# A gated attention and feed-forward block: the first hidden block of chunks 1 to 4 kept in PSUM and split there

**Profile.** The page is one execution under the profiler, slowest core; times in us unless marked ns, Lnnn a source line. Parts: engine busy times, 40 slices in busy tenths (PEclk is TensorE's granted clock), DMA queues, the critical chain, the costliest instruction groups (busy, mean ns, idle before and its releaser), DMA issues.

```text
span 69.7 us, 1951 instructions
## 1 busy us (share of the span) xinstructions
PE 62.5 (90%) x682; PEld 44.5 (64%) x682; DVE 53.8 (77%) x145; ACT 52.4 (75%) x129; POOL 59.1 (85%) x95
## 2 busy tenths in 40 slices
PE   4999669999997969979989999999999999999940
PEld 4997457767774655619648659568677757447830
DVE  0299562899999999999798598798794783996650
ACT  5103789899997899769798598796998998979000
POOL 5679998989999799999899969979979999679800
PEclk9999999999999999999999999999999999999999
DMA  0999999999999100000000301203004003003044
GB/s 2 269 336 266 361 384 339 345 358 358 338 306 285 37 0 9 0 0 0 0 0 24 136 0 41 109 0 121 29 0 160 0 0 150 0 0 150 0 160 141
DMA packets 8408, 9.09 MB, mean 130 GB/s; under 512 B 720, under 2 KB 5456, under 8 KB 8400
## 3 DMA queue, kind: packets, MB, share of 16 engines
q1 hardware_dynamic: 8400, 8.98, 39.9%
HBM read 6.88 MB, written 2.10 MB: 129 GB/s over the span
## 4 chain that ended last, share of the span: by engine, by line
PE 51%; DVE 28%; POOL 7%; ACT 6%; issue 4%; DVEq 0%; ACTq 0%
PE ps_v L336 14%; DVE x L545 10%; PE ps_x L214 6%; POOL hT_lo L760 5%; PE ps_s L286 5%; PE ps_s L285 5%; DVE bn L567 3%; PE ps_t L281 3%; PE ps_v L286 3%; PE ps_v L285 3%; PE ps_t L229 3%; DVE bn L503 3%; PE ps_s L244 3%; PE ps_x L285 3%; ACT xcT L403 3%
## 5 line engine op out<-in xcount | busy, mean ns | idle before, releaser
L760 POOL TENSOR_TENSOR hT_lo<-hT,hT_hi 128x512 f16<-128x512 f32 x15 | 17.4, 1162 | 2.9 <-ACT hT_hi L443 2.7
L593 DVE SCALAR_TENSOR_TENSOR hT<-ps_s,act_g 128x512 f32<-128x512 f32 x16 | 11.0, 690 | 5.2 <-ACT act_g L434 5.1
L434 ACT ACTIVATE act_g<-ps_v 128x512 f32<-128x512 f32 x16 | 9.5, 598 | 3.1 <-PE ps_v L286 3.1
L411 ACT ACTIVATE probs<-ps_s,negmax,rstd 128x64 f32<-128x64 f32 x32 | 10.4, 410 | 0.5 <-POOL negmax L720 0.5
L739 POOL TENSOR_SCALAR x1n<-x,negmean,rstd 128x128 f32<-128x128 f32 x22 | 9.7, 450 | 0.2
L336 PE MATMUL ps_v<-wd_half,hT_hi 128*128 128x128 f16 x68 | 9.3, 219 | 0.4 <-POOL hT_lo L760 0.3
L443 ACT CAST hT_hi<-hT 128x512 f16<-128x512 f32 x15 | 9.2, 613 | 0.6 <-DVE hT L593 0.6
L336 PE MATMUL ps_v<-wd_half,hT_lo 128*128 128x128 f16 x68 | 9.3, 219 | 0.0
L285 PE MATMUL ps_s<-x1T_hi,wu 128*128 128x512 f16 x24 | 9.1, 379 | 0.0
L286 PE MATMUL ps_s<-x1T_lo,wu 128*128 128x512 f16 x24 | 9.1, 379 | 0.0
L403 ACT ACTIVATE xcT<-ps_t 128x512 f32<-128x512 f32 x8 | 4.9, 610 | 4.9 <-PE ps_t L229 4.9
(11 more groups left out here) (87 smaller groups left out, 146.8 us busy)
## 6 DMA issues: line engine op xcount, KB each, us to landing
x_sb<-in_x SPq DMA_DIRECT2D x8, 256.0 KB, 4.6
keys<-in_keysT SPq DMA_DIRECT2D x8, 256.0 KB, 5.5
values_sb<-in_vals SPq DMA_DIRECT2D x8, 256.0 KB, 7.3
out_y<-y SPq DMA_DIRECT2D x7, 256.0 KB, 2.0
out_y<-y SPq DMA_DIRECT2D x2, 128.0 KB, 1.7
wg_int<-in_w_gate SPq DMA_DIRECT2D x1, 192.0 KB, 7.8
wu_int<-in_w_up SPq DMA_DIRECT2D x1, 192.0 KB, 7.6
wd_int<-in_w_down SPq DMA_DIRECT2D x1, 192.0 KB, 6.0
```

The source lines that it names most:

```text
L411: op = act.activation(probs[:, c % 2, t, :], ps_s[c % 2][:, t * S:(t + 1) * S], ACT.Exp, scale=rstd1[:, i:i + 1], bias=negmax[:, c, t:t + 1])
L434: act.activation(act_g[:, n % 3], ps_g[n % 3], ACT.Silu, scale=GATE_SCALE).then_inc(silu_done, 1)
L593: dve.scalar_tensor_tensor(out=hidden(n), in0=ps_u[n % 2][:], scalar=UP_SHIFT, in1=act_g[:, n % 3], op0=ALU.mult, op1=ALU.mult).then_inc(h ...
L760: pool.tensor_tensor(hT_lo[:, m % 6], hidden(n), hT_hi[:, m % 6], ALU.subtract).then_inc(h_lo_done, 1)
```

**Starting point.**

| what | value |
|---|---|
| median of three runs | 71.95 us |
| the profiled execution | 71.48 us |
| its span in the profile | 69.7 us |
| TensorE (PE) busy | 62.5 us, 90% |
| VectorE (DVE) busy | 53.8 us, 77% |
| ScalarE (ACT) busy | 52.4 us, 75% |
| GpSimd (POOL) busy | 59.1 us, 85% |
| TensorE's share of the chain that ended last | 51% |
| from 45 to 50 us, of 5.00 us: PE, DVE, ACT, POOL busy | 5.00, 4.23, 4.32, 4.43 us |
| mean granted clock of TensorE | 0.998 of full speed |

**Task.**

```python
def attention(query, key, value):            # per sequence: 64 x 128
    scores = einsum('bqd,bkd->bqk', query, key) * d ** (-0.5)
    scores = where(tril, scores, -inf)
    return einsum('bqk,bkd->bqd', softmax(scores), value)

def ffn(x, w_gate, w_up, w_down):            # integers of 8 bits, times 1/127
    gate = einsum('bsd,hd->bsh', x, wg)
    up = einsum('bsd,hd->bsh', x, wu)
    return einsum('bsh,dh->bsd', silu(gate) * up, wd)

x = x + tanh(g_xattn[0]) * attention(layernorm(x), ctx, ctx)   # x, ctx: 64 x 64 x 128, float32
x = x + tanh(g_ffn[0]) * ffn(layernorm(x), w_gate, w_up, w_down)   # hidden width 384
```

**Modification.** In chunks 1 to 4 VectorE writes the first unit's h back over the up product, in its PSUM bank, instead of into a buffer of its own. ScalarE casts the high part from there, VectorE (not GpSimd) subtracts it there, and the down product takes the two float16 parts. The up product two units later waits for that subtraction. Only unit 0 stays whole. The negated mean of x1 is no longer made: GpSimd subtracts the mean itself, and makes the shift that ScalarE's half of the normalisation adds in one instruction per tile, where one served two tiles.

```diff
+ON_POOL = 2
...
-        negmean2 = sb("negmean2", [P, CHUNKS * TILES])
...
 
 
 
-        SPLIT = [n for n in range(UNITS - 1) if n % HID >= 1 or n // HID >= LAST - 2]
+        IN_PSUM = [HID * c for c in (1, 2, 3, 4)]
+        WHOLE = [HID * c for c in range(LAST - 2) if HID * c not in IN_PSUM]
+        SPLIT = [n for n in range(UNITS - 1) if n not in WHOLE]
+        IN_SBUF = [n for n in SPLIT if n not in IN_PSUM]
 
         def is_split(n):
             return n in SPLIT
...
             return SPLIT.index(n)
 
         def hidden(n):
+            if n in IN_PSUM:
+                return ps_u[n % 2][:]
             return hT_whole[:, n // HID % 2] if n % HID == 0 else hT[:, (2 * (n // HID) + n % HID - 1) % 4]
+
+
+        def last_in_buffer(n):
+            for m in range(n - 2 * HID, -1, -2 * HID):
+                if m not in IN_PSUM:
+                    return m
+            return None
 
 
         def down_bank(c, t):
...
                     pe.wait_ge(w_ready, 2)
                 if n < 2:
                     pe.wait_ge(pT_copied, LAST + n)
+                elif n - 2 in IN_PSUM:
+                    pe.wait_ge(low_in_psum_done, IN_PSUM.index(n - 2) + 1)
                 else:
                     pe.wait_ge(h_done, n - 1)
                 twice(ps_u[n % 2][:], wu, c, k).then_inc(up_done, 1)
...
                     pe.wait_ge(wd_ready, 1)
                 if n == 1:
                     pe.wait_ge(wd_half_ready, 1)
-                if is_split(n):
-                    pe.wait_ge(h_lo_done, split_index(n) + 1)
+                if n in IN_PSUM:
+                    pe.wait_ge(low_in_psum_done, IN_PSUM.index(n) + 1)
+                elif n in IN_SBUF:
+                    pe.wait_ge(h_lo_done, IN_SBUF.index(n) + 1)
                 else:
                     pe.wait_ge(h_done, n + 1)
                 if k == 0:
...
             def moments2(c):
                 i = slice(c * TILES, (c + 1) * TILES)
                 act.wait_ge(bn2_done, c + 1)
-                act.activation(vareps2[:, i], mean_m2_2[:, i, 2], ACT.Identity, scale=1.0 / (D * XS * XS), bias=eps[:, 1:2])
-                act.mul(negmean2[:, i], mean_m2_2[:, i, 1], -1.0).then_inc(act_moments2_done, 1)
+                act.activation(vareps2[:, i], mean_m2_2[:, i, 2], ACT.Identity, scale=1.0 / (D * XS * XS), bias=eps[:, 1:2]).then_inc(act_moments2_done, 1)
 
             def normalise2_half(c):
                 act.wait_ge(shift2_done, c - 2)
-                for t in (2, 3):
+                for t in range(ON_POOL, TILES):
                     i = c * TILES + t
                     op = act.activation(x1n[:, c, t, :], x1[:, c, t // 2, :, t % 2], ACT.Identity,
                                         scale=rstd2[:, i:i + 1], bias=shift2[:, i:i + 1])
...
             def moments2(c):
                 dve.wait_ge(bn2_done, c + 1)
                 i = slice(c * TILES, (c + 1) * TILES)
-                dve.tensor_scalar(vareps2[:, i], mean_m2_2[:, i, 2], 1.0 / (D * XS * XS), EPS / (XS * XS), ALU.mult, ALU.add)
-                dve.tensor_scalar(negmean2[:, i], mean_m2_2[:, i, 1], -1.0, None, ALU.mult).then_inc(moments2_done, 1)
+                dve.tensor_scalar(vareps2[:, i], mean_m2_2[:, i, 2], 1.0 / (D * XS * XS), EPS / (XS * XS), ALU.mult, ALU.add).then_inc(moments2_done, 1)
 
             def low_part(c):
                 dve.wait_ge(hi_done, c + 1)
...
             def up_times(n):
                 dve.wait_ge(silu_done, n + 1)
                 dve.wait_ge(up_done, n + 1)
-                if n >= 2 * HID:
-                    if is_split(n - 2 * HID):
-                        dve.wait_ge(h_lo_done, split_index(n - 2 * HID) + 1)
+                m = last_in_buffer(n)
+                if n not in IN_PSUM and m is not None:
+                    if m in IN_SBUF:
+                        dve.wait_ge(h_lo_done, IN_SBUF.index(m) + 1)
                     else:
-                        dve.wait_ge(down_done, n - 2 * HID + 1)
+                        dve.wait_ge(down_done, m + 1)
                 dve.scalar_tensor_tensor(out=hidden(n), in0=ps_u[n % 2][:], scalar=UP_SHIFT, in1=act_g[:, n % 3],
                                          op0=ALU.mult, op1=ALU.mult).then_inc(h_done, 1)
+
+            def low_part_in_psum(n):
+                m = split_index(n)
+                dve.wait_ge(h_hi_done, m + 1)
+                dve.tensor_tensor(hT_lo[:, m % 6], hidden(n), hT_hi[:, m % 6], ALU.subtract).then_inc(low_in_psum_done, 1)
 
             def residual2(c):
                 dve.wait_ge(down_done, HID * (c + 1))
...
                     residual2(c - 1)
                 if k == 0 and c >= 1 and c + 3 < CHUNKS:
                     bn_stats2(c + 3)
+                if n in IN_PSUM:
+                    low_part_in_psum(n)
                 if k == 1 and 1 <= c < LAST:
                     low_part(c + 1)
             last_residual2()
...
                     pool.wait_ge(act_moments2_done, c - 1)
                 pool.tensor_tensor(rstd2[:, i], vareps2[:, i], minus_half[:, 0:TILES], ALU.pow).then_inc(rstd2_done, 1)
 
+
             def shift_of_x1(c):
-                half = slice(c * TILES + 2, (c + 1) * TILES)
                 pool.wait_ge(rstd2_done, c + 1)
-                pool.tensor_tensor(shift2[:, half], negmean2[:, half], rstd2[:, half], ALU.mult).then_inc(shift2_done, 1)
+                for t in range(ON_POOL, TILES):
+                    i = c * TILES + t
+                    op = pool.tensor_scalar(shift2[:, i:i + 1], mean_m2_2[:, i, 1:2], rstd2[:, i:i + 1], -1.0, ALU.mult, ALU.mult)
+                op.then_inc(shift2_done, 1)
 
             def normalise2(c, tiles):
                 pool.wait_ge(rstd2_done, c + 1)
                 for t in tiles:
                     i = c * TILES + t
-                    op = pool.tensor_scalar(x1n[:, c, t, :], x1[:, c, t // 2, :, t % 2], negmean2[:, i:i + 1],
-                                            rstd2[:, i:i + 1], ALU.add, ALU.mult)
-                if tiles[-1] != 1 or c >= 3:
+                    op = pool.tensor_scalar(x1n[:, c, t, :], x1[:, c, t // 2, :, t % 2], mean_m2_2[:, i, 1:2],
+                                            rstd2[:, i:i + 1], ALU.subtract, ALU.mult)
+                if c >= 3 or tiles[-1] == TILES - 1:
                     op.then_inc(x1n_done, 1)
 
             def gate_weights():
...
             normalise2(2, range(TILES))
             for c in range(LAST):
                 if 3 <= c + 2 < CHUNKS:
-                    normalise2(c + 2, (0, 1))
-                if is_split(HID * c):
+                    normalise2(c + 2, range(ON_POOL))
+                if HID * c in IN_SBUF:
                     hidden_low_part(HID * c)
                 hidden_low_part(HID * c + 1)
                 if c + 3 < CHUNKS:
```

More of the change, by code:

```diff
@@ L133, in build @@
         shift2_done, x1n_act_done = sem("shift2_done"), sem("x1n_act_done")
-        h_hi_done, h_lo_done = sem("h_hi_done"), sem("h_lo_done")
+        h_hi_done, h_lo_done, low_in_psum_done = sem("h_hi_done"), sem("h_lo_done"), sem("low_in_psum_done")
         x1T_in_psum, hi_done, lo_done = sem("x1T_in_psum"), sem("hi_done"), sem("lo_done")
```

**Estimate beforehand.** TensorE was taken to bound the second half, with the limit moving to VectorE: 4.89 - 4.83 = 0.06 us a chunk, 0.24 us over four, from 71.95 to about 71.7 us, put at 71.8 us for VectorE's gaps; range 70.9 to 72.8.

**Effect.** The kernel now needs 9.9% more time.

The changed kernel takes 79.01 us (median of four runs, 78.99 to 79.06) against 72.01 us for the kernel before in the same session: the ratio is 1.099, 95% interval 1.093 to 1.104. It is 7.0 us slower.

The account below looks back on a forecast made before the run.

Parts of the forecast that it names:

- The step that failed: On GpSimd, the edit to normalisation and shift was said only to rearrange small operations; no time was given for it.
- The removal on TensorE: Chunks 1 to 4: splitting the first block's down product takes 0.44 us off TensorE in each, 1.76 us in all.
- The limit moves from TensorE to VectorE: Chunks 1 to 4: one more subtraction makes VectorE busy 4.83 us a chunk, while TensorE alone could run 4.45 us.
- The gain of the PSUM part: Chunks 1 to 4: a chunk shortens from 4.89 to 4.83 us, 0.06 us each, 0.24 us over four.
- The way to a slower kernel: Chunks 1 to 4: the new subtraction delays VectorE's next product 0.23 us, TensorE waits for x1's low part: 72.9 us; slower by over 1%: 0.28.

Follow-up runs that it names:

- GpSimd edit alone: Kernel before, with GpSimd subtracting the mean from the statistics tile and making the shift tile by tile, first h blocks still whole float32: 79.12 us, ratio 1.096.
- PSUM part alone: Changed kernel with normalisation, shift and negated mean as in the kernel before; the first h block of chunks 1 to 4 stays split in PSUM: 71.42 us, ratio 0.987.

**Why the prediction was wrong.**

**The main cause, which it left out.** The forecast was 71.8 us, 70.9 to 72.8; measured were 79.01 us. GpSimd's instruction that normalises one 128x128 tile of x1 took 450 ns when it added a negated mean and multiplied, and 802 ns when it subtracts the mean and multiplies. The instruction runs 22 times, 7.7 us in all, and GpSimd, with about 0.5 us of idle time in a chunk of 4.9 us, had no room for it: it became the engine that sets the pace, at 5.42 us a chunk. The changed kernel with nothing but the subtraction turned into an addition, so that GpSimd's tiles are shifted by twice the mean, took 71.55 us; with the subtraction, 79.01 us. With the mean copied into a tile of its own and still subtracted it took 79.09 us, so it is the operation and not where its operand lies. The GpSimd edit alone, on the kernel before, took 79.12 us: it is the whole loss. Why this operation is slow on GpSimd, no run shows.

**The step that failed.** The prediction said that GpSimd's edit only rearranges small operations, and gave it no term in the sum. For the shift that held by itself: made tile by tile it adds about 0.3 us a chunk (262 ns for one tile, twice a chunk, where 195 ns served two), which GpSimd's idle 0.5 us can take. With the subtraction there as well it lengthens the chunk: GpSimd's work rose from 4.39 us by 0.70 us for two normalised tiles and by 0.3 us for the shift, to about 5.4 us. For the normalisation it did not hold: the edit changed the operation of an instruction that runs 22 times over 128x128 elements, for which the profile before had a duration in its old form only. The new form was taken to cost the same, and no reason was given. In the kernel before, GpSimd was the second busiest engine, 85% of the span and 4.43 us of each 5.00 us in this stretch, so a term of its own was needed there.

**The removal on TensorE: right.** A float32 down product of 0.89 us was to become a split one of 0.45 us, in four chunks. With the PSUM part alone the split products take 0.45 us there. Unit 0 is not the only one that stays whole: the last unit, 23, does too, before and after. The sum of TensorE's busy time is no measure of it: it was 62.5 us before, 62.0 us with the PSUM part alone, and 64.0 us with the GpSimd edit alone, which leaves TensorE's products as they were.

**The limit moves from TensorE to VectorE: right in part.** With the PSUM part alone the chain passes through VectorE's subtraction for x1 once in each chunk from 42 to 57 us, and TensorE waits for it. But VectorE is not full: it was forecast to be busy for 4.83 us a chunk and has one gap of 0.27 us in 4.88 us, so 4.61 us of work. In that gap it waits for ScalarE, and ScalarE has a gap of 0.26 us in which it waits for VectorE. Which of the two sets the pace, no run separates. The lengths of the single instructions were close: the subtraction from PSUM took 0.69 us (forecast from 681 ns), ScalarE's cast from PSUM 0.58 us (forecast from 618 ns). Part of what the sum had too high shows in the start times: the next product starts 0.61 us after the new subtraction (49.99 to 50.60), not 0.68 us, and the product behind x1's subtraction 0.59 us after it (51.20 to 51.79), where it was 0.70 us in the kernel before (50.10 to 50.80). Storing the product took 0.70 us in PSUM and 0.69 us in SBUF.

**The gain of the PSUM part: direction right, size short.** The forecast was 0.24 us, from 4.83 us a chunk instead of 4.89. The PSUM part alone gave 71.42 us against 72.06 us, 0.6 us, and by the ratio of 0.987 (0.981 to 0.994) 0.9 us. A middle chunk lasted 4.88 us in its profiled execution, as before, so the gain did not come from where it was forecast. From VectorE's subtraction for x1 of chunk 2 to that of chunk 7 it took 24.09 us against 24.92 us; the first of these five steps is shorter by 0.40 us (4.89 against 5.29), the fourth by 0.16 us (4.80 against 4.96) and the last by 0.26 us (4.63 against 4.89). That is one execution of each; why just these three shrink was not tested. So the direction of this forecast came true for a reason other than the one given.

**The way to a slower kernel: not the one that came.** It was VectorE running late and TensorE waiting for it, 72.9 us. With the PSUM part alone the waits it named are there: VectorE's next product starts right behind the new subtraction, and from 36 to 57 us TensorE's products wait three times for x1's low part, 0.7 us in all. The loss is not there: a chunk is 4.88 us, no longer than before. TensorE has 0.44 us less to do in it, more than the longest of these waits, 0.3 us.

**A rule by which both forms would cost the same.** At equal shapes, addition and multiplication took 450 ns and subtraction and multiplication 802 ns. The Trainium skill, in GPSIMD Engine Reference, section Elementwise — side-by-side cycle accounting, says that a loop of at most two operations an element is bound by its read and write port, at 1.03 cycles an element. By that rule both pairs would take the same time; the runs disagree, and the measurement decides. The subtractions of two tensors in this kernel, of 512 elements a partition, take 1,051 ns (x minus its mean) and 1,161 ns (h minus its high part, stored as float16). The same section has 4,497 ns for GpSimd's addition of two tensors at 2,048 elements, which makes 1,124 ns for 512, an estimate. The traces' 1,051 and 1,161 ns lie close to it, so there is no sign of such a price there, but no run has an addition of two tensors beside them. What is shown to be slow is the subtraction of a scalar per partition.

**What to carry to other kernels.**

An edit that exchanges one operation for its twin (subtract the mean for add the negated mean) is a new instruction to the engine, and its duration is unknown until a trace has it; take it from a run or give it a range. Price such an edit on every engine by count times size against that engine's idle time in the stretch: here 0.70 us for two tiles a chunk stood against 0.5 us of room, in a part of the change that was not priced at all. And when one change has two independent parts, run each alone: the part in PSUM gained 0.6 to 0.9 us by itself, and of that nothing is seen beside the part on GpSimd (79.01 us with both, 79.12 us with the latter alone).

**What the runs showed of the hardware that was not expected.**

GpSimd's operation of a 128x128 float32 tile with a scalar per partition took 450 ns for add and multiply, 802 ns for subtract and multiply, 799 ns for multiply and subtract, and 612 ns for subtract alone; the last two are from one run each. The scalar's place, between other numbers in the tile of the statistics or in a tile of its own, made no difference (802 and 804 ns). VectorE wrote a 128x512 float32 product into PSUM in 0.70 us and into SBUF in 0.69 us.
